# Dealing the count columns of a dense graph layer to the lower and upper PSUM rows

**Profile.** The page is one execution under the profiler, slowest core; times in us unless marked ns, Lnnn a source line. Parts: engine busy times, 40 slices in busy tenths (PEclk is TensorE's granted clock), DMA queues, the critical chain, the costliest instruction groups (busy, mean ns, idle before and its releaser), DMA issues. The chain is left out here.

```text
span 8063.3 us, 84596 instructions
## 1 busy us (share of the span) xinstructions
PE 4438.3 (55%) x22286; PEld 2818.1 (35%) x22286; DVE 4811.4 (60%) x9073; ACT 810.4 (10%) x2511; POOL 4872.3 (60%) x4964
## 2 busy tenths in 40 slices
PE   3266666666666666332000999934444444446999
PEld 2254445445444444331000544422222222222232
DVE  8799999999999999668950000223333333335555
ACT  1011111111111111010000000001111111110000
POOL 6577777777777777677776000177777777762000
PEclk7555555555555555555555999856666666667999
DMA  9633333333333333300100988533333333333333
GB/s 343 224 99 99 99 99 99 99 100 102 100 99 99 99 99 99 108 14 1 32 0 13 394 315 313 201 91 106 106 105 104 104 106 106 105 93 95 124 106 108
DMA packets 466394, 968.21 MB, mean 120 GB/s; under 512 B 166592, under 2 KB 250008, under 8 KB 446383
## 3 DMA queue, kind: packets, MB, share of 16 engines
q1 hardware_dynamic: 303822, 831.07, 28.5%
q0 software_dynamic: 159280, 118.46, 8.0%
q10 hardware_dynamic: 3128, 16.61, 0.6%
HBM read 594.05 MB, written 371.65 MB: 120 GB/s over the span
## 5 line engine op out<-in xcount | busy, mean ns | idle before, releaser
L743 POOL DMA_INDIRECT ga_rows<-table,all_src x1568 | 1545.5, 986 | 530.9 <-issue 476.6
L130 POOL DMA_INDIRECT adj<-gr_value,gr_cell x1568 | 1531.8, 977 | 494.4 <-issue 481.0
L1277 POOL DMA_INDIRECT em_rows<-table,em_index x1568 | 1481.6, 945 | 486.9 <-issue 445.0
L125 DVE TENSOR_SCALAR_CACHE_REDUCE gr_same<-gr_key,gr_query 128x784 bf16<-128x784 f32 (+31 forms) x1568 | 1186.1, 822 | 1.8 <-issue 1.3
L1344 PE MATMUL li_acc<-li_adj,li_parts 128*64 128x512 f16 (+1 forms) x5733 | 672.8, 371 | 690.2 <-DMA li_adj<-adj 668.4
L1711 DVE TENSOR_TENSOR_SCAN em_run<-em_flags,em_run,em_ps_m 128x512 f32<-128x512 bf16 x196 | 250.8, 1279 | 1337.9 <-PE em_ps_m L1692 1337.9
L1261 PE MATMUL ga_ps_r<-all_ident,ga_scaled 128*128 128x128 f32 x2352 | 583.9, 420 | 756.9 <-DVE ga_run L923 756.9
L1261 PE MATMUL em_ps_r<-all_ident,em_rows 128*128 128x128 f32 x784 | 218.6, 434 | 1120.3 <-DMA em_rows<-table,em_index 1120.3
L1261 PEld LDWEIGHTS ga_ps_r<-all_ident,ga_scaled 128*128 128x128 f32 x2352 | 473.9, 223 | 846.2 <-issue 829.8
L923 DVE TENSOR_TENSOR_SCAN ga_run<-ga_keep,ga_entry,ga_ps_r 128x512 f32<-128x512 bf16 x588 | 730.1, 1270 | 64.5 <-DVE ga_entry_d L918 38.3
L1261 PE MATMUL ga_ps_b<-all_ident,ga_run 128*128 128x128 f32 x2352 | 590.8, 401 | 301.0 <-ACT ga_back L806 301.0
(11 more groups left out here) (367 smaller groups left out, 6351.1 us busy)
## 6 DMA issues: line engine op xcount, KB each, us to landing
li_adj<-adj SPq DMA_DIRECT2D x147, 1632.0 KB, 8.9
sums_heads<-ga_back SPq DMA_DIRECT2D x196, 816.0 KB, 3.6
adj<-gr_zero SPq DMA_DIRECT2D x102, 784.0 KB, 4.6
filled<-gr_zero SPq DMA_DIRECT2D x196, 256.0 KB
em_fill<-filled SPq DMA_DIRECT2D x196, 256.0 KB, 3.5
em_flags<-flags SPq DMA_DIRECT2D x392, 128.0 KB
sums<-em_back SPq DMA_DIRECT2D x196, 256.0 KB, 2.1
dt_adj<-adj SPq DMA_DIRECT2D x49, 896.0 KB, 4.6
```

Source lines behind the costliest of these rows:

```text
L125: return nc.vector.tensor_scalar(self.same[:, slot, 0:upto], self.key[:, run, 0:upto], self.query[:, run, at], 0.0, ALU.is_equal, ALU.add, ...
L130: return pool.indirect_dma_start(d["adj"], bass.IndirectOffsetOnAxis(self.cell[:, run, e:e + 1], 0), self.value[:, run, e:e + 1], None)
L743: pool.indirect_dma_start(rows[:, b, u * TW:(u + 1) * TW], None, d["table0"], bass.IndirectOffsetOnAxis(m.src[:, c * U + u:c * U + u + 1], ...
L1277: pool.indirect_dma_start(rows[:, b, slot(u) * D:(slot(u) + 1) * D], None, table, bass.IndirectOffsetOnAxis(index[:, b, u:u + 1], 0)).then ...
```

**Timings so far.**

| | before |
|---|---|
| median of 3 runs | 8060.02 us (8057.51 to 8063.48) |
| the profiled execution | 8065.07 us |
| its span in the profile | 8063.3 us |
| light phase: first to last product with counts (starts) | 4434.0 to 5162.0 us |
| PE busy over the span | 4438.3 us (55%) |
| POOL / DVE busy over the span | 4872.3 us (60%) / 4811.4 us (60%) |
| DMA over the span | 968.21 MB, mean 120 GB/s |
| loads of counts, `li_adj<-adj` | 147 of 1632.0 KB |

**Task.**

```python
def _lightgcn_layer(x, src, dst, num_nodes):
    msgs = x[src]
    summed = jax.ops.segment_sum(msgs, dst, num_segments=num_nodes)
    counts = jax.ops.segment_sum(jnp.ones((src.shape[0],), x.dtype), dst, num_segments=num_nodes)
    return summed / jnp.maximum(counts, 1.0)[:, None]

for _ in range(NUM_LAYERS):      # 3
    x = _lightgcn_layer(x, src, dst, n)
```

**Modification.** The columns are dealt to the halves by blocks of 128 and no longer by chunks of 512: the first 26 blocks go to the lower rows (six chunks of 512 and one of 256), the other 23 to the upper rows (five chunks of 512 and one of 384). The border sums move from rows 64 to 127 of bank 7 to those of bank 6, in the product's place at the end of the order. Transposes and copies follow the new places.

```diff
-UPPER = -(-COLS // 2)
+LOWER = 26
+UPPER = -(-LOWER * P // CHUNK)
...
-        def place(k):
-
-            half = k // UPPER
-            return slice(half * D, (half + 1) * D), k % UPPER
-        ordered = [k for j in range(UPPER) for k in range(j, COLS, UPPER)]
+        def piece(half, bank):
+
+            lo = half * LOWER * P + bank * CHUNK
+            return slice(half * D, (half + 1) * D), lo, min(CHUNK, (NPAD if half else LOWER * P) - lo)
+
+        def place(b):
+
+            half = b >= LOWER
+            bank, o = divmod((b - half * LOWER) * P, CHUNK)
+            return slice(half * D, (half + 1) * D), bank, o
+        ordered = [(half, bank) for bank in range(UPPER) for half in range(2) if piece(half, bank)[2] > 0]
         upper = slice(D, 2 * D)
-        edge_sum, edge_turned = acc[upper, UPPER, 0:RUNS * P], acc[:, UPPER, RUNS * P:RUNS * (P + D)].rearrange("p (r w) -> p r w", w=D)
+        edge_sum, edge_turned = acc[upper, UPPER - 1, 0:RUNS * P], acc[:, UPPER, 0:RUNS * D].rearrange("p (r w) -> p r w", w=D)
...
-                    for k in ordered:
-                        out, bank = place(k)
-                        last = nc.tensor.matmul(acc[out, bank, 0:span(k)], parts[:, h, i, :], adj[:, q % ABUFS, k * CHUNK:k * CHUNK + span(k)],
-                                                start=i == 0 and h == 0, stop=False)
+                    for half, bank in ordered:
+                        out, lo, n = piece(half, bank)
+                        nc.tensor.matmul(acc[out, bank, 0:n], parts[:, h, i, :], adj[:, q % ABUFS, lo:lo + n], start=i == 0 and h == 0, stop=False)
...
-                        if b == UPPER * 4:
+                        if b == LOWER:
                             last.then_inc(half_t, 1)
                             pe.wait_ge(half_t, layer + 1)
...
-            both = bank + UPPER < COLS
-            n = span(bank + UPPER) if both else CHUNK
-            if n < CHUNK:
-                copy(wide[0:D, bank, n:CHUNK], acc[0:D, bank, n:CHUNK])
-            return copy(wide[0:P if both else D, bank, 0:n], acc[0:P if both else D, bank, 0:n])
+            (_, _, low), (_, _, high) = piece(0, bank), piece(1, bank)
+            if high <= 0:
+                return copy(wide[0:D, bank, 0:low], acc[0:D, bank, 0:low])
+            if high < low:
+                copy(wide[0:D, bank, high:low], acc[0:D, bank, high:low])
+            return copy(wide[:, bank, 0:high], acc[:, bank, 0:high])
```

More of the change, by code:

```diff
@@ L1304, in phase_light @@
         rows = d["adj"].rearrange("(b p w) o -> p b (w o)", p=P, w=WCOL)
-        def span(k):
-            return min(CHUNK, NPAD - k * CHUNK)
-        def place(k):
-            half = k // UPPER
-            return slice(half * D, (half + 1) * D), k % UPPER
-        ordered = [k for j in range(UPPER) for k in range(j, COLS, UPPER)]
+        def piece(half, bank):
[6 more added lines that the diff above has]
+        ordered = [(half, bank) for bank in range(UPPER) for half in range(2) if piece(half, bank)[2] > 0]
         upper = slice(D, 2 * D)
-        edge_sum, edge_turned = acc[upper, UPPER, 0:RUNS * P], acc[:, UPPER, RUNS * P:RUNS * (P + D)].rearrange("p (r w) -> p r w", w=D)
+        edge_sum, edge_turned = acc[upper, UPPER - 1, 0:RUNS * P], acc[:, UPPER, 0:RUNS * D].rearrange("p (r w) -> p r w", w=D)
         act_banks, dve_banks = [0, 2, 4, 6], [1, 3, 5]
@@ L1357, in _ @@
                 pe.wait_ge(pick_ready, 1)
-                for k in ordered:
-                    out, bank = place(k)
-                    n = span(k)
+                for half, bank in ordered:
+                    out, lo, n = piece(half, bank)
                     for h in range(PARTS):
                         for r in range(RUNS):
-                            last = nc.tensor.matmul(acc[out, bank, 0:n], edge_parts[:, h, r, :], pick[:, r, k * CHUNK:k * CHUNK + n],
+                            last = nc.tensor.matmul(acc[out, bank, 0:n], edge_parts[:, h, r, :], pick[:, r, lo:lo + n],
                                                     start=False, stop=h == PARTS - 1 and r == RUNS - 1)
@@ L1369, in _ @@
                     for b in range(lo, hi):
-                        out, bank = place(b // 4)
-                        o = b % 4 * P
-                        if b == UPPER * 4:
+                        out, bank, o = place(b)
+                        if b == LOWER:
                             last.then_inc(half_t, 1)
@@ L1378, in keep @@
         def keep(copy, bank):
-            both = bank + UPPER < COLS
-            n = span(bank + UPPER) if both else CHUNK
-            if n < CHUNK:
-                copy(wide[0:D, bank, n:CHUNK], acc[0:D, bank, n:CHUNK])
-            return copy(wide[0:P if both else D, bank, 0:n], acc[0:P if both else D, bank, 0:n])
+            (_, _, low), (_, _, high) = piece(0, bank), piece(1, bank)
[4 more added lines that the diff above has]
+            return copy(wide[:, bank, 0:high], acc[:, bank, 0:high])
         def done(bank):
-            return sum(k % UPPER <= bank for k in range(COLS))
+            return sum(other <= bank for half, other in ordered)
         @block.scalar
@@ L1406, in _ @@
                 for bank in act_banks:
-                    act.wait_ge(edge_added, layer * COLS + done(bank))
+                    act.wait_ge(edge_added, layer * len(ordered) + done(bank))
                     keep(nc.scalar.copy, bank).then_inc(wide_act, 1)
@@ L1442, in _ @@
                 for bank in dve_banks:
-                    dve.wait_ge(edge_added, layer * COLS + done(bank))
+                    dve.wait_ge(edge_added, layer * len(ordered) + done(bank))
                     keep(nc.vector.tensor_copy, bank).then_inc(wide_dve, 1)
```

**Predicted.** TensorE was taken to bound the light phase through its longer lower queue; 47.5 us from turns and 2.5 us between layers gave 50 us, or 8010 us, and 4 us for late loads made 8014 us, range 8006 to 8034.

**Effect.** New time over old: 0.9939, so faster.

| | before | after |
|---|---|---|
| median | 8060.84 us (8057.51 to 8063.48, 4 runs) | 8012.65 us (8010.16 to 8014.03, 4 runs) |
| ratio | | 0.9939, 95% interval 0.9926 to 0.9951 |
| span of the profiled execution | 8063.3 us | 8011.0 us |

The median fell by 48.2 us.

The account below looks back on a forecast made before the run.

Parts of the forecast that it names:

- The price of a column: Light phase: 1.51 us a turn over 3584 lower columns, 0.42 ns a column.
- Upper products behind lower ones: Light-phase turns: lower rows are the longer queue, 3584 columns then 3328; upper ones, 2944 then 3200, hide behind them.
- Weight loads: Light-phase turns: the number of products and weight loads stays at 14 a turn.
- Corrections and last copy: Between layers: half a bank less of corrections saves 0.66 us, the halved copy perhaps 0.2 us; 2.5 us in three layers.
- Late loads: Supply of counts, most likely first layer: need 397 GB/s, 2.5% under 407 GB/s; late blocks take 4 us off the gain.
- The strongest rival: Supply of counts: DMA holds only 370 GB/s, TensorE waits every block, time near 8056 us; within 0.2% given 0.08.
- the main term: Light phase, TensorE's path: 256 columns fewer, 0.108 us a turn, times 441 turns, saves 47.5 us.

**Why the prediction was right.**

**The main cause.** In the three light layers (the products with the matrix of counts) TensorE's products set the time. A turn is the pass of one part of a block's node values over all columns, 14 products; there are 441, and each lasted as long as the half of the PSUM rows with more columns. The change took that half from 3584 to 3328 columns, the turn from 1.51 to 1.405 us, and the products of the three layers from 672.9 to 625.7 us in the profiles. That is 47.2 us, of the 48.2 us by which the median fell (8060.84 to 8012.65 us). With 28 blocks put back in the lower rows and all else of the new code kept, the kernel took 8061.16 us at 1.51 us a turn, where it had been before.

**The price of a column was right.** The forecast took 0.42 ns a column from one turn (1.51 us over 3584) and 47.5 us for 256 columns in 441 turns; 47.2 us came. With 27 blocks, 128 columns fewer than 28, the kernel took 8035.7 us, 25.5 us off.

**Upper products behind lower ones: right, though the rows before left it open.** The forecast took the upper rows to hide behind the lower ones as a shorter queue. The old deal fits two readings: two queues side by side, or neighbours that go in step, each pair as long as its longer product. Both give 3584 and 3328 columns for the deals of before and after. With the same products ordered so that the pairs would add up to 3584 columns and the queues to 3328, a turn took 1.405 us and the kernel 8008.05 us: two queues. And with 25 blocks below and the upper half longer by 128 columns a turn took 1.40 us again, 8008.73 us: the longer half counts, not the lower one.

Weight loads, which the forecast counted as 14 a turn before and after, hide under products. In 70 us of the first layer after, TensorE's products were busy for 70.00 us, and 700 weight loads of 106 to 110 ns filled 38.38 us, 0.77 us of each turn of 1.405 us. They start two at a time, one for each half:

```profile
4560.02 0.11 PEld L1347 LDWEIGHTS li_acc<-li_adj,li_parts 128*64 128x64 bf16 x1
4560.02 0.11 PEld L1348 LDWEIGHTS li_acc<-li_adj,li_parts 128*64 128x64 bf16 x1
```

The Trainium skill, "TensorE: Matmul & The Clock Gate", section "The mechanism", says under "What overlaps and what doesn't" that a weight load overlaps products in flight only when it goes to other rows of the array; a few lines earlier it also allows a load into a background weight buffer. Here both halves use all 128 rows and the loads hide all the same, so this trace does not agree with the first; it cannot show whether the second is what happens.

**Corrections and last copy: 2.5 us forecast, about 1 us came.** Behind each layer's products TensorE adds the border's corrections, and ScalarE copies the last bank; both have fewer columns now. The price at full clock was right: the last copy fell from 0.58 to 0.37 us and the corrections from 9.25 to 8.61 us, 0.85 us a layer. With the same deal in another order and the corrections at full clock, the first gap between layers took 26.1 us, where the kernel before took 27.0 us with its corrections at full clock. What failed was to take one correction at full clock for all three. Two of three began at a mean granted clock near 0.6 after, and one of three before; such a one took 10.30 us after and 10.79 us before. So the two gaps between layers took 55.5 us before and 55.6 us after, and only the work behind the third layer's products became shorter, by 1.1 us.

**Late loads: 4 us taken off the gain, none came.** The forecast added 4 us for blocks of counts that would come late. The need was put rightly at 397 GB/s, but the supply was read as 407 GB/s, the mean of 70 us in the kernel before, in which the buffers had filled before it was over. The same stretch of that kernel in parts shows it:

```profile
4500.00:4510.00 10.00, 10.00 (x96) 5.07 (x94) 0.00 (x0) 0.00 (x0) 0.00 (x0) 1.00 1.02 428
...
4530.00:4540.00 10.00, 10.00 (x96) 5.07 (x94) 0.00 (x0) 0.00 (x0) 0.00 (x0) 1.00 0.98 360
```

After, with TensorE taking more, the DMA moved 424 GB/s over the whole stretch, and TensorE waited for no load within the layers. The strongest rival, that 370 GB/s was all the DMA could hold and the time would stay near 8056 us, fell with it: 370 GB/s was what TensorE took. The Trainium skill, "DMA: Bandwidth & Descriptors", section "Where 436 GB/s comes from", puts the ports' ceiling at 435 GB/s and says that for loads from HBM about 358 GB/s, a core's half of its stack, is the limit. This trace, of one core alone with 424 and 420 GB/s over 130 us, agrees with the first; the second was no limit here.

The misses, 1.5 us too many and 4 us too few, lie on opposite sides and partly cancel. So it is in part luck that 8014 us came as close to 8012.65 us as it did; the main term, 47.5 us forecast and 47.2 us measured, is not luck.

**What to carry to other kernels.**

Where products of 64 weight columns fill the lower and the upper PSUM rows side by side, add up the streamed columns of each half in a turn, with the odd product (here the 256 border columns) on its side, and deal by the finest unit there is until the two sums meet. The one other order tried here left the turn at 1.405 us, so the pairing did not have to match here. A DMA rate read while a consumer holds its buffers is the consumer's rate; the supplier's is read while it still fills them. What is left here, as an estimate from these rows: an even deal would be 3264 columns, 64 less at 0.42 ns in 441 turns, 12 us; and at 424 GB/s a block of 1.67 MB takes 3.94 us against 4.21 us of products, so the loads would become the limit after 0.27 us a block, 40 us in all.

**What was not expected of the hardware.**

The granted clock of the corrections changed from layer to layer in one execution. TensorE had run all out before, then did two transposes in the 2.3 us from the last product to the first correction, in every layer, before and after alike (it then waited 1.56 us for VectorE each time); yet the first 4.3 us of the corrections ran at 1.00 (2.4 GHz) in some layers and at a mean of 0.60 to 0.63, a mixture with the lower level of 1.2 GHz, in others. With the same lengths and other neighbours all three corrections ran in 8.61 us, and with the new order two of three took 10.30 us. Over the six profiles 8 of 18 corrections began slow. What decides it within so short a gap stays open; it is worth 1.5 to 1.7 us each time.
